# Early gathers of raw rows, a destination table made inside the loop, and a longer ring

### Which function is being tuned?

```python
h = jnp.maximum(_layernorm(x, axis=-1), 0.0)
msg_in = jnp.concatenate([h[src], h[dst], e], axis=-1)
messages = jax.nn.silu(msg_in @ w1 + b1) @ w2 + b2
gates = jax.nn.sigmoid(msg_in @ wg + bg)
messages = messages * gates
agg = jax.ops.segment_sum(messages, dst, num_segments=n)
deg = jax.ops.segment_sum(jnp.ones((dst.shape[0],), h.dtype), dst, num_segments=n)
agg = agg / jnp.maximum(deg, 1.0)[:, None]
h_new = jax.nn.silu(jnp.concatenate([h, agg], axis=-1) @ wu + bu)
return x + h_new
```

### Which lines change?

The first four chunks no longer gather from `src_table`. GpSimd gathers rows of `x` for them while the table is built, these are normalised and transposed like nodes, and TensorE multiplies them with the source weights straight into the sum of the chunk. Only the first two quads of `dst_table` are made ahead of the loop; the rest is made in pairs of tiles between halves. The own part of the node update is wholly inside the loop. The ring has seven chunks, three of them in the place of `x`, which is loaded again for each group's update. The split of the biases stands ahead of the last group's normalisation.

```diff
-RING = 4
+RING = 7
+RAW = 4
+RAW_HALVES = 2 * RAW
+DST_EARLY = 2
+PAIRS = -(-NTILES // 2)
+DST_AT = {16 * k - 34: k for k in range(2 * DST_EARLY, PAIRS)}
+OWN_AT = {368 if q == QUADS - 1 else 32 * q + 8: q for q in range(QUADS)}
...
+        places_x = xs[:, 0:3 * HALF * QUAD, :].rearrange("p (k t r) d -> p k t (r d)", k=3, t=TILES)
+        gath = [sb(f"gath{k}", [P, TILES, 2 * D]) for k in range(RING - 3)] + [places_x[:, k, :, :] for k in range(3)]
+        raw_x = [flat(gath[i // 16])[:, i % 16 * D:(i % 16 + 1) * D] for i in range(RAW_HALVES * HALF)]
+        raw_hT = [flat(gath[2 + r // 4])[:, r % 4 * 512:(r % 4 + 1) * 512] for r in range(RAW_HALVES)]
...
 GpSimd, ahead of the loop:
+                pool.wait_ge(idx_first_in, 16)
+                for i in range(RAW_HALVES * HALF):
+                    gather(x, raw_x[i], idx[:, i:i + 1]).then_inc(raw_in[i // HALF], 16)
                 pool.wait_ge(idx_in, 16)
+                pool.wait_ge(normed_done, QUADS)
                 all_stored(pool, src_stored)
-                for p in range(2 * RING):
+                for p in range(RAW_HALVES, 2 * RING):
                     gathers(p)
 GpSimd, ring space:
-                    if c >= RING:
-                        pool.wait_ge(z_sum, 2 * (c - RING) + h + 1)
+                    if c >= RING + RAW:
+                        pool.wait_ge(z_sum, summed(2 * (c - RING) + h))
+                    elif c >= RING + 2:
+                        pool.wait_ge(z_done, 4 * (c - RING - 1))
+                    elif c >= RING:
+                        pool.wait_ge(raw_normed, 4 * (c - RING + 1))
 VectorE, ahead of the loop:
             for g in range(NODE_STATS):
                 moments(g)
                 variance(g, STATS[g], STATS[g + 1])
+                if g == NODE_STATS - 1:
+                    dve.wait_ge(edge_w_in, W_EDGE)
+                    split_biases(dve)
                 normalise(g)
             bases(dve)
+            raw_moments(0)
             relative(dve)
+            raw_scales(0)
+            destinations(dve, range(DST_EARLY))
+            raw_moments(1)
             check_windows(dve)
+            raw_scales(1)
 ScalarE, ahead of the loop:
+            deviation(NODE_STATS)
+            act.wait_ge(h_tr, QUADS)
+            for r in range(4):
+                raw_norm(r)
+            all_stored(act, src_stored)
+            for r in range(4):
+                raw_relu(r)
+            deviation(NODE_STATS + 1)
+            for r in range(4, 8):
+                raw_norm(r)
+                if r > 4:
+                    raw_relu(r - 1)
+            raw_relu(7)
 TensorE, in the loop:
+                        if raw(p):
+                            pe.wait_ge(raw_hT_done, p + 1)
+                            for i in range(HALF):
+                                nc.tensor.matmul(zp[b][:, i * 2 * D:(i + 1) * 2 * D], raw_hT[p][:, i * P:(i + 1) * P],
+                                                 w_node[:, 0:2 * D], start=(i % 2 == 0), stop=False,
+                                                 skip_group_check=True)
...
-                        if p in OWN_LATE:
+                        if p in OWN_AT:
                             pe.wait_ge(msg_done, p)
-                            own_products(OWN_LATE[p], 1 - p % 2)
+                            own_products(OWN_AT[p], 1 - p % 2)
+                        if p in DST_AT:
+                            pe.wait_ge(msg_done, p)
+                            pair_products(DST_AT[p])
...
+            if p - 1 in DST_AT:
+                pe.wait_ge(pair_staged, DST_AT[p - 1] - 2 * DST_EARLY + 1)
```

More of the change, by code:

```diff
@@ L27 @@
 QUADS = -(-NTILES // QUAD)
-FLAG_AT = 4
 STATS = [0, 4, 12, 24, 36, NTILES]
-OWN_EARLY = 7
-OWN_LATE = {80 + 8 * k: OWN_EARLY + k for k in range(QUADS - OWN_EARLY)}
+RAW_STATS = [0, RAW_HALVES * HALF // 2, RAW_HALVES * HALF]
+DST_EARLY = 2
+EARLY_BASE = DST_EARLY * QUAD * P - WINDOW
+PAIRS = -(-NTILES // 2)
+DST_AT = {16 * k - 34: k for k in range(2 * DST_EARLY, PAIRS)}
+OWN_AT = {368 if q == QUADS - 1 else 32 * q + 8: q for q in range(QUADS)}
 BASES = 16
@@ L43, in node_start, with pair_tiles @@
     return min(t * P, N - P)
+def pair_tiles(k):
+    return range(2 * k, min(2 * k + 2, NTILES))
 def quad_tiles(q):
@@ L94, with raw, summed, pairs_stored @@
 DIRECT_OF = {direct_chunk(j): j for j in range(DIRECTS)}
+def raw(p):
+    return p < RAW_HALVES
+def summed(p):
+    return p + 1 - RAW_HALVES
+def pairs_stored(c):
+    return max(0, min((SLOPE * c + BAND + WINDOW - 1) // (2 * P), PAIRS - 1) - 2 * DST_EARLY + 1)
 def gathered_tiles(p):
+    if raw(p):
+        return []
     return half_tiles(p)[:-1] if fetched_by_row(p) else half_tiles(p)
@@ L195, in gnn_program @@
         normed = [act_in[0], act_in[1], msg[0], msg[1]]
-        stage_src = [flat(gath[k // 2])[:, (k % 2) * 1024:(k % 2 + 1) * 1024] for k in range(4)]
+        stage_src = [flat(gath[2 + k // 2])[:, (k % 2) * 1024:(k % 2 + 1) * 1024] for k in range(4)]
+        raw_x = [flat(gath[i // 16])[:, i % 16 * D:(i % 16 + 1) * D] for i in range(RAW_HALVES * HALF)]
+        raw_hT = [flat(gath[2 + r // 4])[:, r % 4 * 512:(r % 4 + 1) * 512] for r in range(RAW_HALVES)]
+        spare = dcol[:, :].bitcast(fp32)
+        x_back, u_gate, stage_pair = (spare[:, k * QUAD * D:(k + 1) * QUAD * D] for k in range(3))
         stage_dst = [flat(sig[0]), flat(sig[1]), acts[:, :, :, :].rearrange("p k t d -> p (k t d)"),
@@ L226, in gnn_program @@
         normed_done = sem("normed_done")
+        idx_first_in = sem("idx_first_in")
+        raw_in = [sem(f"raw_in{r}") for r in range(RAW_HALVES)]
+        raw_ready = sem("raw_ready")
+        raw_normed = sem("raw_normed")
+        raw_tr = sem("raw_tr")
+        raw_hT_done = sem("raw_hT_done")
+        pair_up = sem("pair_up")
+        pair_staged = sem("pair_staged")
+        pair_stored = sem("pair_stored")
+        x_back_in = sem("x_back_in")
         h_tr = sem("h_tr")
@@ L258, in load_edge_indices, with store_table @@
             sp.dma_start(dcol[:, :], dst_cols[:, :]).then_inc(dcol_in, 16)
[L260 to L271, removed]
+        def store_table(sp, side, quads):
+            table, staged, stage, stored = ((src_table, staged_src, stage_src, src_stored),
+                                            (dst_table, staged_dst, stage_dst, dst_stored))[side]
+            for q in quads:
+                sp.wait_ge(staged, q + 1)
+                if len(quad_tiles(q)) == QUAD:
+                    n0 = q * QUAD * P
+                    sp.dma_start(table[n0:n0 + QUAD * P, :].rearrange("(t p) c -> p t c", p=P),
+                                 stage[q % 4].rearrange("p (t c) -> p t c", t=QUAD)).then_inc(stored[q % 4], 16)
+                else:
+                    sp.dma_start(table[N - P + NODE_REPEATED:N, :], stage[q % 4][NODE_REPEATED:P, 0:2 * D]) \
+                        .then_inc(stored[q % 4], 16)
         def prepare(pool):
@@ L354, in gnn_program @@
         W_NODE, W_EDGE = 16, 16 * 4
+        NODE_STATS = len(STATS) - 1
         def nodes_act(act):
@@ L358, in deviation @@
                 act.wait_ge(var_done, g + 1)
-                s = slice(STATS[g], STATS[g + 1])
+                s = slice(STATS[g], STATS[g + 1]) if g < NODE_STATS else \
+                    slice(RAW_STATS[g - NODE_STATS], RAW_STATS[g - NODE_STATS + 1])
                 nc.scalar.activation(stat[:, 2, s], stat[:, 1, s], ACT.Sqrt).then_inc(dev_done, 1)
@@ L384, in nodes_act, with raw_norm, raw_relu @@
                     src_rows(q - 1)
+                nc.scalar.memzero(sums[:, 0, q * WIDE:(q + 1) * WIDE]).then_inc(zeroed, 1)
             src_rows(QUADS - 1)
-            for k in range(2):
-                nc.scalar.memzero(sums[:, k, :]).then_inc(zeroed, 1)
+            def raw_norm(r):
+                g = r // 4
+                act.wait_ge(raw_ready, g + 1)
+                if r >= 4:
+                    act.wait_ge(raw_tr, r - 3)
+                for j in range(HALF):
+                    i = r * HALF + j
+                    last = nc.scalar.activation(normed[r % 4][:, j, :], raw_x[i], ACT.Identity, bias=stat[:, 0, i:i + 1],
+                                                scale=stat[:, 2, i:i + 1])
+                last.then_inc(raw_normed, 1)
+            def raw_relu(r):
+                act.wait_ge(raw_tr, r + 1)
+                nc.scalar.activation(raw_hT[r], mp[(QUADS + r) % 2][:, 0:512], ACT.Relu).then_inc(raw_hT_done, 1)
+            deviation(NODE_STATS)
[11 more added lines that the diff above has]
+            raw_relu(7)
             nc.scalar.activation(warm[:, :], ones[:, 0:1], ACT.Sigmoid)
-            for q in range(OWN_EARLY):
-                own_rows(act, q, q % 2)
         def own_rows(act, q, bank):
@@ L431, in normalise, with raw_moments, raw_scales @@
                     last.then_inc(normed_done, 1)
-            for g in range(len(STATS) - 1):
+            def raw_moments(g):
+                a, b = RAW_STATS[g], RAW_STATS[g + 1]
```

(144 more changed lines are left out.)

65 lines of the change are left out of this document (42 added, 23 removed).

### What did one profiled run look like?

The page is one execution under the profiler, slowest core; times in us unless marked ns, Lnnn a source line. Parts: engine busy times, 40 slices in busy tenths (PEclk is TensorE's granted clock), DMA queues, the critical chain, the costliest instruction groups (busy, mean ns, idle before and its releaser), DMA issues.

```text
span 1972.4 us, 46803 instructions
## 1 busy us (share of the span) xinstructions
PE 1813.3 (92%) x12257; PEld 1619.1 (82%) x12257; DVE 1529.1 (78%) x2486; ACT 676.9 (34%) x845; POOL 1437.9 (73%) x1529
## 2 busy tenths in 40 slices
PE   7899999999999989899999889999989999999997
PEld 6699989879888878888888778888878888888886
DVE  7588888778778778777777777777877777777876
ACT  4333333333333333333333333333333333333332
POOL 0777777777777777777777777777777777777774
PEclk9899999999999999999999999999999999999999
DMA  9766667666666666666666666666766666666663
GB/s 267 244 173 180 178 173 185 171 170 175 169 170 174 175 172 177 171 170 171 174 169 174 170 170 168 176 172 167 181 171 172 172 174 170 175 169 171 173 170 103
DMA packets 159666, 345.46 MB, mean 175 GB/s; under 512 B 40838, under 2 KB 85444, under 8 KB 159396
## 3 DMA queue, kind: packets, MB, share of 16 engines
q0 software_dynamic: 72720, 198.67, 38.9%
q1 hardware_dynamic: 79204, 139.81, 26.3%
q10 hardware_dynamic: 7472, 3.94, 0.8%
HBM read 326.26 MB, written 16.00 MB: 174 GB/s over the span
## 4 chain that ended last, share of the span: by engine, by line
POOL 51%; issue 19%; PE 11%; DMA 7%; DVE 5%; SPq 5%; ACTq 2%; ACT 1%; POOLq 0%; DVEq 0%
POOL gath L777 51%; DMA gath<-src_table,idx 5%; PE zp L1036 4%; SPq L700 2%; PE mp L1059 2%; DVE zp L908 2%; PE sum_p L1073 2%; PE mp L1051 1%; PE zp L488 1%; DMA lhs<-in_dst_rows 1%; ACTq L700 1%; ACTq L690 1%; PE mp L482 1%; SPq L690 1%; DMA dst_table<-sig 1%
## 5 line engine op out<-in xcount | busy, mean ns | idle before, releaser
L777 POOL DMA_INDIRECT gath<-src_table,idx x1515 | 1435.4, 947 | 510.8 <-issue 450.4
L1036 PE MATMUL zp<-rhs,lhs 128*128 128x256 f32 x3126 | 745.3, 382 | 4.4 <-DMA rhs<-dst_table 4.4
L908 DVE TENSOR_TENSOR zp<-zp,gath 128x1024 f32<-128x1024 f32 (+1 forms) x391 | 468.4, 1198 | 288.6 <-DMA gath<-src_table,idx 248.2
L1036 PEld LDWEIGHTS zp<-rhs,lhs 128*128 128x128 f32 x3126 | 568.9, 192 | 66.7 <-DMA rhs<-dst_table 4.6
L821 ACT COPY aT<-mp 128x512 f32<-128x512 f32 x391 | 228.7, 585 | 943.5 <-PE mp L1051 878.9
L829 ACT ACTIVATE sig<-zp 128x1024 f32<-128x1024 f32 x391 | 400.0, 1023 | 281.3 <-DVE zp L908 243.1
L1059 PEld LDWEIGHTS mp<-w_square,aT 128*128 128x128 f32 x3126 | 416.3, 194 | 10.2
L1059 PE MATMUL mp<-w_square,aT 128*128 128x128 f32 x3126 | 415.9, 276 | 0.0
L1073 PE MATMUL sum_p<-hot,msgs 128*128 128x64 f32 x3126 | 394.6, 269 | 1.1 <-DVE msgs L931 1.0
L1073 PEld LDWEIGHTS sum_p<-hot,msgs 128*128 128x128 f32 x3126 | 380.8, 192 | 2.0 <-DVE msgs L931 1.7
L1051 PE MATMUL mp<-ident,acts 128*128 128x128 f32 x1563 | 244.6, 279 | 81.9 <-DVE acts L921 80.2
(11 more groups left out here) (92 smaller groups left out, 352.4 us busy)
## 6 DMA issues: line engine op xcount, KB each, us to landing
lhs<-in_dst_rows SPq DMA_DIRECT2D x196, 256.0 KB
lhs<-in_e_ch SPq DMA_DIRECT2D x196, 256.0 KB
direct<-src_table ACTq DMA_DIRECT2D x3072, 1.0 KB
direct<-src_table SPq DMA_DIRECT2D x3072, 1.0 KB
gath<-src_table,idx POOLq DMA_INDIRECT x1515
rhs<-dst_table SPq DMA_DIRECT2D x196, 64.0 KB
src_table<-gath SPq DMA_DIRECT2D x12, 512.0 KB, 3.7
dst_table<-sig SPq DMA_DIRECT2D x6, 512.0 KB, 5.1
```

The costliest lines, as they stand in the source:

```text
L777: return pool.indirect_dma_start(out=to, out_offset=None, in_=table[:, :], in_offset=bass.IndirectOffsetOnAxis(ap=index, axis=0))
L908: last = nc.vector.tensor_tensor(z[:, 0:n, :], z[:, 0:n, :], gath[c % RING][:, tiles[0]:tiles[0] + n, :], ALU.add)
L1036: last = nc.tensor.matmul(zp[b][:, i * 2 * D:(i + 1) * 2 * D], lhs[c % 2][:, t * P:(t + 1) * P], rhs[c % 2][:, :], start=(i % 2 == 0), sto ...
```

### How long did it take before?

| what | value |
|---|---|
| time, median of 3 runs (lowest to highest) | 1972.9 us (1971.54 to 1973.34) |
| the profiled execution: time / span | 1974.25 us / 1972.4 us |
| busy in the span: TensorE (PE), its weight loads (PEld) | 1813.3 us (92%), 1619.1 us (82%) |
| VectorE (DVE), ScalarE (ACT), GpSimd (POOL) | 1529.1 us (78%), 676.9 us (34%), 1437.9 us (73%) |
| granted TensorE clock, mean | 0.99 |
| DMA engines: busy share and rate from 20 to 40 us | 1.00, 300 GB/s |
| DMA engines: busy share and rate from 400 to 800 us | 0.67, 173 GB/s |
| split of the biases on VectorE, in the chain | 39.85 to 44.13 us |
| chain that ended last, by engine | POOL 51%, issue 19%, PE 11%, DMA 7%, DVE 5% |

### What happened to the run time?

New time over old: 0.9926, so faster.

The changed kernel took 1958.3 us (median of 5 runs, 1952.2 to 1964.4) against 1972.4 us for the kernel before (5 runs, 1971.5 to 1973.3): ratio 0.9926, 95% interval 0.9901 to 0.9951. It is 14 us faster where 33 us were forecast, just above the forecast range of 1928 to 1958 us. Its runs spread over 12 us, those of the kernel before over 2 us. The profiled execution was the fastest one, 1952.2 us with a span of 1950.3 us.

What follows compares the result with a forecast made beforehand. GpSimd's row gathers were taken to bound the loop: 40 us off its path, less 7 us for a later source table, gave 33 us net and a forecast of 1940 us, range 1928 to 1958.

Steps and rivals of the forecast that it cites:

- GpSimd bounded the kernel before, and 32 gathers leave its path: In the loop: GpSimd's gathers, 1.252 us apart, set the pace; doing 32 before the table is ready saves 40 us.
- the table is complete later: Before the loop: more DMA traffic and the bias split make the source table's last store 7 us later.
- ring waits "a few us": In the first chunks: GpSimd's waits for ring space may cost a few us.
- TensorE must still keep up ... GpSimd stays the bound: In the loop: additions cost TensorE 60 to 80 us against a slack of 196 x 1.0 us, so GpSimd still paces.
- The strongest way to slower: In the loop: 34 insertions each drain TensorE over 5 us, it paces throughout, end near 1985 us; chance of slower 0.06.

### Why the prediction missed

**Main cause of the measured outcome.** The change lets GpSimd end its gathers 24.5 us earlier, but the kernel gained only 14 us, because after it the loop of TensorE, VectorE and SyncE, and no longer GpSimd, set the end. What slowed this loop was SyncE's full queue together with the pairs of destination tiles that now stand in the loop; relief of either one gave the end back to GpSimd. With SyncE fetching 48 instead of 64 of its single rows the changed kernel came to a ratio of 0.9868 to the kernel before (0.9852 to 0.9884), where the change alone has 0.9926 (0.9901 to 0.9951); with the pairs left out 0.9864, with both 0.9864; fewer rows fetched by SyncE in the kernel before gave 1.0005. So the loop costs 0.0058 to 0.0062 x 1972 = 11 to 12 us, uncertain by some 6 us for the spread of both; against the run with 25 gathers left out, taken on the same chip as two of the reliefs (0.9914), it is 9 to 10 us.

**Right: GpSimd bounded the kernel before, and 32 gathers leave its path.** 32 x 1.252 = 40 us. The last gather moved from 1948.5 to 1924.0 us; what stands between 40 and 24.5 us follows.

**Right in kind: the table is complete later.** 7 us were taken for more DMA traffic and for the moved split of the biases; the first table gather came 5.4 us later (57.8 against 52.4 us). No run parted the two causes.

**Mis-sized: ring waits "a few us", left out of the sum.** GpSimd had one wait of 6.3 us, at 116 to 123 us, for the products of the fourth chunk's second half, whose transposed rows lie in the ring place that it fills next. With 3 ns more for each gather (950 against 947 ns on the page, 4 us over 1,483), GpSimd's account is -40 + 5.4 + 6.3 + 4 = -24 us, and its last gather measured -24.5 us. In the runs with a relief, in which GpSimd has the end, the gain is 0.0132 to 0.0136 x 1972 = 26 to 27 us. So even with the loop out of the way it would not have been 33 us.

**Failed: "TensorE must still keep up ... GpSimd stays the bound".** This step set 60 to 80 us of added products against a slack of 1.0 us per chunk and asked of TensorE alone; SyncE's queue and VectorE behind it were put at nothing. With 25 gathers (31 us) left out of the changed kernel, the time stayed at 0.9914, and GpSimd was done 66 us before the end. So GpSimd was not the bound. The 8.7 us a chunk on which the slack was founded held for a loop without pairs. SyncE needs some 8.5 us a chunk in the same order (three loads, sixteen row fetches at 0.32 us and an address read), so there was hardly 0.2 us to spare in that queue, and the forecast never counted it. In the changed kernel SyncE had no pause before 112 of 194 loads (60 before), and VectorE waited 95.6 us for destination indices (3.4 us before). The pace from 150 to 650 us was 9.5 us a chunk instead of 8.7 us, hardly better than GpSimd's 9.7 us, while the loop began several chunks behind.

TensorE's part of the step held. With SyncE fetching fewer rows, and with all pairs and own rows still in place, the pace was 9.0 us a chunk: (9.0 - 8.7) x 196 = 59 us, and eight raw halves at 1.73 us make 14 us more, 73 us in all. TensorE's weight loads filled 90% of that stretch (86% in the changed kernel, 89% from 200 to 300 us in the kernel before), so there it was near its own limit. The changed kernel's 9.5 us is longer than SyncE's 8.5 us and than TensorE's 9.0 us: neither sets it alone. That each is held up by the other in turn, as SyncE loads only after TensorE's products of an earlier chunk and TensorE waits for what VectorE makes of the load, fits the waits of both but was not tested by itself.

The page "DMA: Bandwidth & Descriptors" of the Trainium skill says (section "Issuing engines are not separate DMA queues") that starting DMAs from several engines saves only the sequencer's time of starting them, which it calls usually small beside the DMA. No run here sets this time against that of the DMA itself; against the loop it is large: a row of 1 KB costs 0.32 us of queue, sixteen of them 5.2 us of the 9.5 us of a chunk, and with a quarter of SyncE's row fetches left out the kernel gained 11 us.

**Missed on the way: TensorE gains nothing at the start.** VectorE's first activation product, which TensorE transposes next, came at 84.1 us instead of 92.3 us, but each of the eight raw halves has 1.73 us of TensorE's products more. The activation product of the ninth half, the first without raw products, came at 129.5 us against 126.9 us. The chain of the changed kernel, a half's raw products (L1211), then its edge products (L1218) (start, us):

```profile
77.81 3.44 PE zp L1211 x8
81.25 1.73 PE zp L1218 x8
```

So 40 us less for GpSimd came with 2.6 us more for TensorE. A loop with 248 us of waits for gathers has room for that; after the change no such wait was left to take it up.

**The strongest way to slower** (each of 34 insertions drains TensorE for over 5 us, so that its loop sets the pace throughout, 1985 us) was right in its form and wrong in its size and cause. The loop did set the pace, at 1958 us. But leaving out the 21 pairs made it faster by 0.2 us a chunk, 0.2 x 196 / 21 = 1.9 us a pair. Seen singly, the 11 pairs that have no node update and no own rows near them took 0.9 us more over four halves than plain ones did (19.5 against 18.7 us, between starts of ScalarE's sigmoid); the other 10 stand two halves behind a node update. What own rows cost was not tested.

**Open.** Why late loads cost as much as they do was not taken apart further: whether SyncE's issue time or the longer landing behind it weighs more. Why the changed kernel spreads over 12 us was not tested either, and with it where the 6 us between its fastest and its median execution go.

### What carries over to other kernels?

Before counting on a bottleneck's relief, find the pace of everything else once it is relieved, and look at the issuing queues too: here SyncE, which never counts as busy, needed 8.5 of 8.7 us in its queue. The waits of the consumer hint at who paces: if the wait for the old bottleneck (here VectorE's 248 us for gathered rows) is gone after a change, the end has passed to another, and the test is to relieve the old one further (31 us less of gathers gave nothing). Work that fills an engine's wait may be free where it stands and dear elsewhere: VectorE's one-hot rows, 1.28 us a chunk, cost 20 us when they were moved behind the activation product.

### What did the runs show of the hardware?

- A single-row DMA of 1 KB takes 0.32 us of SyncE's queue from one to the next (5.19 us for sixteen), while the DMA engines are not full: their share from 200 to 300 us was 0.71.
- In the changed kernel TensorE was busy 5.1 of the 18 us from 60 to 78 us, and the granted clock there is 0.50 to 0.51, the 1.2 GHz level; in the kernel before it was busy throughout and had 1.00. The first eight raw products, at 77.81 us, took 3.44 us and the next eight products, at 81.25 us, 1.73 us. The stretch from 60 to 80 us (busy of PE, PEld, DVE, ACT, POOL, then clock, DMA share, GB/s):

```profile
60.00:80.00 20.00, 7.06 (x29) 4.88 (x28) 7.76 (x18) 10.72 (x25) 15.12 (x17) 0.51 0.40 113
```

- GpSimd's gathers of 128 rows of 512 B of `x` start as far apart as those of 128 rows of 1 KB of the table, 1.25 us: between these two sizes the pace does not go by the bytes.

```profile
8.71 0.94 POOL L927 DMA_INDIRECT gath<-in_x,idx  x1 [0.30 <-issue]
9.96 0.94 POOL L927 DMA_INDIRECT gath<-in_x,idx  x1 [0.30 <-issue]
```
